# Outer convolution taps of even blocks on ScalarE and GpSimd, of odd blocks on VectorE, with a new order of turns

## The chip, the cores and the metric

The kernel runs on the 8 cores of one Trainium2 chip. Each core computes four of the 32 sequences and holds its own copy of the weights; nothing is exchanged. The time is device microseconds of the slowest core. In the rows PE is TensorE, PEld its weight loads, DVE VectorE, ACT ScalarE, POOL GpSimd and SP the engine that issues most DMAs.

## The reference

Four residual layers over x (32 x 256 x 256, float32), with a context of 77 positions:

```python
x = x + xattn0(layernorm(x), ctx)       # 16 heads of 16
x = x + bit_ffn(layernorm(x))           # the layer that is changed
x = x + xattn1(layernorm(x), ctx)
x = x + moe(layernorm(x))               # 16 experts and a shared one, 4 chosen

def bit_ffn(x):
    h = bit_linear(x, w1)               # activations to 8 bits per row, weights ternary; 256 -> 1024
    h = depthwise_conv1d(h)             # 3 taps along the sequence, zero padded, plus bias
    h = silu(h)
    return bit_linear(h, w2)            # 1024 -> 256
```

For each of the 1024 channels the convolution is w[0] * h[n-1] + w[1] * h[n] + w[2] * h[n+1] + b. The second bit_linear scales each token by the largest magnitude over all 1024 channels, so none of it can start before the last channel is through silu.

## The kernel before

A core's 1024 tokens are two streams of 512 (two sequences each), called 0 and 1. Each stream runs the whole network with its own SBUF arena and four PSUM banks of 128 x 512, A to D, so that one fills the other's waits. `stream_steps` lists the steps of a stream; on every engine a generator per stream (`program`) issues that engine's share of each step and yields between pieces. `merge` (line 389) resumes the two generators in the order that the string of the engine in `TURNS` (line 133) writes out: "0" is a turn of stream 0, "1" of stream 1. Each engine's queue is thus fixed by hand at build time and works in order; between engines only semaphores order the work. An instruction that waits holds back everything behind it on its engine, of both streams.

The feed-forward layer goes over eight blocks m of 128 channels. Its names:

- PE (line 661, step `ffh`): the block's product into bank A for even m, B for odd m (L673, four matmuls of 128x512), and two blocks later the transposes of the finished block into bank C or D (L683).
- ACT, `conv_taps` (line 787): the centre tap with the bias from the bank into `hid` (L792). For even m also the left tap, w[0] * h, into a tap buffer in SBUF (L799). In `ff_silu` (line 801) silu of the block in place (L806), which for even m waits for `conv_ready`, for odd m until bank B is free.
- DVE, `conv_outer` (line 964): for odd m the left tap from the bank onto `hid` (L970) and then the right tap (L974), for even m the right tap alone (L974). Each reads the bank, multiplies and adds. The right tap frees the bank. Then the largest magnitude of the transposed block (L981, `am_block`).
- GpSimd (line 1333): for even m, once the bank is free, the tap buffer is added to `hid` (L1339), which raises `conv_ready`.

The tap buffer has two slots, used in turn by the even blocks. In the queue of ACT the silu of block m stands behind the centre tap of block m + 1.

After the blocks DVE forms the scale of each token (L1182 to L1192, `inv2`), PE spreads it over a bank (L658), DVE multiplies and rounds each block (L1201 and L1212, step `q2`), PE makes the second product (L696, step `w2`), DVE adds it to the residual `xr` (L1219) and takes its statistics (L951, L957, L961 `neg_mean`, L962 `var_eps`). GpSimd makes 1/sqrt (L1282, `rstd`), ACT normalises (L835), PE transposes and makes the query projection of the second attention layer (L573) and then its scores (L592). GpSimd builds block-diagonal keys for it (L1310). Lines L1132 to L1166 are residual and quantisation ahead of the blocks (`xsT_hi` L870 on ACT, `xsT_lo` L1166 on DVE).

## Time and profile before

| | |
|---|---|
| three runs | 366.97, 369.3 and 385.07 us, median 369.3 |
| profiled execution | 367.16 us, span of its slowest core 364.7 us (core 4) |
| spans of the eight cores | 361.7 to 364.7 us |
| busy over the span | PE 91%, DVE 64%, ACT 49%, GpSimd 46% |

The page says 364.3 us for the span and the list of cores 364.7 for the same core. All times below are read from the profiled execution, in us from the start of the span. Shares over the whole span mix stages: the first attention layer ends near 84 us, the feed-forward layer takes the stretch from there to some 134 us, the second attention layer the one to 216 us, and the experts the rest. A release is told from semaphores, so a wait names the engine that came last.

### The profile page before, as it was taken

The numbers are of one execution on the slowest core, as the hardware profiler recorded it, in microseconds if no ns is written. First come the engines' busy times: TensorE is split into PE (matmuls) and PEld (weight loads), VectorE is DVE, ScalarE is ACT, GpSimd is POOL, SyncE is SP. The second block draws the span as 40 slices with busy tenths as digits, with TensorE's granted clock in tenths as the row PEclk, the third lists the DMA queues.
The fourth block names the chain that finished last, engine by engine and source line by source line (L and its number), as shares of the span: only waits on it lengthen the run. The fifth ranks groups of instructions, "written<-read, shape, count | busy, mean of one in ns | idle before, by whom it ended". The sixth has DMA issues, their size and how long they took to land.

```text
span 364.3 us, 5288 instructions; the slowest of 8 cores (361.7 to 364.7 us)
## 1 busy us (share of the span) xinstructions
PE 330.1 (91%) x1924; PEld 270.5 (74%) x1924; DVE 233.9 (64%) x493; ACT 178.2 (49%) x304; POOL 168.4 (46%) x130
## 2 busy tenths in 40 slices
PE   0999999999676868989999989999999999999995
PEld 0756889977465553676889857898888988898885
DVE  1438988677989989887767675344444634555323
ACT  1465346256875414465675562545444444435440
POOL 0197179312221128069000112497556767666781
PEclk9999999999989696999999999999999999999998
DMA  7996100000464000000011503442836155571003
GB/s 138 274 163 140 29 3 0 2 0 2 44 146 140 2 0 1 2 1 3 0 45 43 175 0 120 88 177 53 253 114 235 55 164 153 183 227 69 2 0 115
DMA packets 33444, 30.58 MB, mean 84 GB/s; under 512 B 22354, under 2 KB 25452, under 8 KB 33420
## 3 DMA queue, kind: packets, MB, share of 16 engines
q1 hardware_dynamic: 31620, 27.32, 27.2%
q10 hardware_dynamic: 1800, 2.94, 3.0%
q8 instruction: 15, 0.25, 0.3%
q14 instruction: 9, 0.07, 0.1%
HBM read 28.51 MB, written 1.74 MB: 83 GB/s over the span
## 4 chain that ended last, share of the span: by engine, by line
PE 72%; DVE 17%; ACT 5%; DMA 2%; issue 2%; POOL 1%; DVEq 0%; ACTq 0%; POOLq 0%
PE bank_A L732 13%; PE bank_B L732 12%; PE bank_D L619 8%; PE bank_D L746 7%; PE bank_C L746 7%; PE bank_C L605 4%; PE bank_A L592 4%; PE bank_B L592 4%; PE bank_B L645 2%; DVE arena L974 2%; DMA att_w<-in_att_w 2%; DVE am_block L981 2%; PE bank_D L573 2%; PE bank_C L573 1%; DVE arena L1201 1%
## 5 line engine op out<-in xcount | busy, mean ns | idle before, releaser
L1236 DVE TENSOR_TENSOR w_lo<-raw_w,w_hi 128x768 fp32r<-128x768 f32 x34 | 46.6, 1384 | 45.3 <-ACT w_hi L896 45.3
L1354 POOL TENSOR_TENSOR u_lo<-arena,u_hi 128x512 fp32r<-128x512 f32 x34 | 45.5, 1344 | 29.7 <-ACT u_hi L925 29.5
L1348 POOL TENSOR_TENSOR arena<-arena 128x512 f32<-128x512 f32 x32 | 47.4, 1488 | 22.9 <-ACT arena L916 22.9
L1282 POOL TENSOR_TENSOR rstd<-var_eps,neg_half 128x4 f32<-128x4 f32 x8 | 8.1, 1014 | 94.4 <-DVE var_eps L962 94.4
L925 ACT ACTIVATE u_hi<-arena 128x512 fp32r<-128x512 f32 x34 | 21.2, 629 | 57.8 <-DVE arena L1260 55.6
L766 ACT ACTIVATE arena<-bank_C 128x512 f32<-128x512 f32 (+2 forms) x50 | 25.7, 526 | 45.2 <-PE bank_C L605 40.8
L1260 DVE TENSOR_TENSOR arena<-arena,bank_B 128x512 f32<-128x512 f32 x34 | 22.9, 683 | 33.4 <-POOL arena L1348 21.6
L619 PEld LDWEIGHTS bank_D<-vals,arena 128*128 128x128 f32 (+1 forms) x320 | 38.9, 192 | 2.6 <-DVE arena L1120 1.5
L619 PE MATMUL bank_D<-vals,arena 128*128 128x51 f32 (+3 forms) x320 | 39.2, 269 | 1.2 <-DVE arena L1120 1.2
L896 ACT ACTIVATE w_hi<-raw_w 128x768 fp32r<-128x768 f32 x34 | 28.2, 838 | 5.2 <-PE bank_D L746 5.1
L732 PE MATMUL bank_A<-xmT_hi,w_hi 128*128 128x512 f32 x68 | 27.1, 399 | 0.3 <-ACT arena L916 0.3
L732 PE MATMUL bank_A<-xmT_hi,w_lo 128*128 128x512 f32 x68 | 26.7, 393 | 0.0
L732 PE MATMUL bank_B<-xmT_hi,w_hi 128*128 128x512 f32 x68 | 26.6, 391 | 0.0
L732 PE MATMUL bank_B<-xmT_hi,w_lo 128*128 128x512 f32 x68 | 26.6, 391 | 0.0
L732 PE MATMUL bank_A<-xmT_lo,w_hi 128*128 128x512 f32 x68 | 26.5, 389 | 0.0
L732 PE MATMUL bank_B<-xmT_lo,w_hi 128*128 128x512 f32 x68 | 26.5, 389 | 0.0
L605 PEld LDWEIGHTS bank_C<-ident,arena 128*128 128x128 f32 (+1 forms) x160 | 19.2, 140 | 9.4 <-issue 2.2
L916 ACT ACTIVATE arena<-bank_A 128x512 f32<-128x512 f32 x34 | 19.7, 591 | 12.6 <-PE bank_A L732 12.3
L605 PE MATMUL bank_C<-ident,arena 128*128 128x128 f32 (+1 forms) x160 | 24.5, 275 | 0.3 <-ACT arena L783 0.2
L783 ACT ACTIVATE arena<-arena 128x924 f32<-128x924 f32 (+1 forms) x32 | 21.8, 712 | 4.4 <-DVE arena L1109 4.4
L1339 POOL TENSOR_TENSOR arena<-arena 128x510 f32<-128x510 f32 x8 | 10.3, 1292 | 29.1 <-DVE arena L974 29.1
L592 PE MATMUL bank_A<-arena 128*128 128x308 f32 (+2 forms) x64 | 21.4, 439 | 1.2 <-ACT arena L766 1.0
(172 smaller groups left out, 830.5 us busy)
## 6 DMA issues: line engine op xcount, KB each, us to landing
raw_w<-in_moe_w SPq DMA_DIRECT2D x34, 384.0 KB, 4.7
arena<-comb_rows SPq DMA_DIRECT2D x16, 512.0 KB, 6.2
raw_w<-in_ff_w ACTq DMA_DIRECT2D x4, 512.0 KB, 6.9
att_w<-in_att_w SPq DMA_DIRECT2D x6, 256.0 KB, 4.4
xin<-in_x SPq DMA_DIRECT2D x4, 256.0 KB, 7.2
out<-xr SPq DMA_DIRECT2D x4, 256.0 KB, 2.3
v_rows_scratch<-v_keys SPq DMA_DIRECT2D x4, 154.0 KB
v_rows<-v_rows_scratch SPq DMA_DIRECT2D x8, 72.0 KB, 3.1
```

Of the source, the lines that this page charges most:

```text
L592: mm = nc.tensor.matmul(bank[b][:, (lo - h0) * CTX:(hi - h0) * CTX], st.qT[:, o, t * P:(t + 1) * P], st.kblk[:, seq, o, lo - 8 * o:hi - 8 ...
L605: mm = nc.tensor.transpose(bank["C"][0:n, j * P:(j + 1) * P], st.prob[:, t % 2, r:r + n], ident[:])
L619: mm = nc.tensor.matmul(bank["D"][:, lo * VW:(hi + 1) * VW], st.probT[0:n, i, :], st.vals[0:n, t // (T // NB), c, 0:hi - lo + 1, :].rearra ...
L732: mm = nc.tensor.matmul(bank[b][:], w[:, k, :], x[:, k, :], start=j == 0, stop=j == 3 * KD - 1)
L746: mm = nc.tensor.matmul(st.yb[t // 2][:, t % 2 * D:(t % 2 + 1) * D], u[:, n % 2, t * P:(t + 1) * P], st.w2(w, n), start=n == 0 and j == 0 ...
L766: return nc.scalar.activation(out, src, func, **kw).then_inc(st.bank_free[b], 1)
L783: nc.scalar.activation(part, part, ACT.Exp, scale=HD ** -0.5).then_inc(st.p_ready, 1)
L896: nc.scalar.activation(st.w_hi[:, n % SPLIT_SLOTS, :], st.raw[:, n % RAW_SLOTS, :], ACT.Copy).then_inc(st.hi_ready, 1)
L1236: nc.vector.tensor_tensor(st.w_lo[:, n % SPLIT_SLOTS, :], st.raw[:, n % RAW_SLOTS, :], st.w_hi[:, n % SPLIT_SLOTS, :].bitcast(F32), ALU.su ...
L1260: nc.vector.tensor_tensor(st.m_t[:, n % 2, :], st.m_silu[:, n % 2, :], bank["B"][:], ALU.mult).then_inc(bank_free["B"], 1)
L1348: nc.gpsimd.tensor_tensor(st.m_silu[:, n % 2, :], st.m_silu[:, n % 2, :], st.comb_b[:, c % 2, j, :], ALU.mult).then_inc(st.u_ready, 1)
L1354: nc.gpsimd.tensor_tensor(st.u_lo[:, n % 2, :], st.m_t[:, n % 2, :], st.u_hi[:, n % 2, :].bitcast(F32), ALU.subtract).then_inc(st.ulo_read ...
```

## The change

The right tap of even blocks moves from DVE to ACT (multiplication, into the second slot of the tap buffer) and GpSimd (addition). ACT's third pass now frees bank A. GpSimd makes two additions for each even block, the second after the first is done (new semaphore `left_done`), and raises `conv_ready` after the second. Since both slots serve one block, the left tap of block m waits for `conv_ready` of block m - 2, where it waited for that of block m - 4. DVE has nothing to do for the taps of even blocks; odd blocks stay as they were. The strings of turns are written anew for all five engines.

```diff
 TURNS = {
-    "sp": "01010110001111000001010011001001010110100101011110001110011",
...
+    "sp": "01010100101001011001100010110000111111001001011011010010011",
...
@@ conv_taps, ScalarE
-                if m >= 4:
-                    act.wait_ge(st.conv_ready, m // 2 - 1)
-                nc.scalar.activation(st.tap[:, m // 2 % 2, :, 1:S], h[:, :, 0:S - 1], ACT.Copy, scale=conv_w[:, m, 0:1]).then_inc(st.taps_ready, 1)
+                if m >= 2:
+                    act.wait_ge(st.conv_ready, m // 2)
+                nc.scalar.activation(st.tap[:, 0, :, 1:S], h[:, :, 0:S - 1], ACT.Copy, scale=conv_w[:, m, 0:1]).then_inc(st.taps_ready, 1)
+                nc.scalar.activation(st.tap[:, 1, :, 0:S - 1], h[:, :, 1:S], ACT.Copy, scale=conv_w[:, m, 2:3]).then_inc(st.bank_free[b], 1)
@@ conv_outer, VectorE
-                if m % 2:
-                    st.links.mark(nc.vector.scalar_tensor_tensor(out=h[:, :, 1:S], in0=psum[:, :, 0:S - 1], scalar=conv_w[:, m, 0:1],
-                                                                 in1=h[:, :, 1:S], op0=ALU.mult, op1=ALU.add))
-                    yield
-                    st.links.wait()
+                st.links.mark(nc.vector.scalar_tensor_tensor(out=h[:, :, 1:S], in0=psum[:, :, 0:S - 1], scalar=conv_w[:, m, 0:1],
+                                                             in1=h[:, :, 1:S], op0=ALU.mult, op1=ALU.add))
+                yield
+                st.links.wait()
                 nc.vector.scalar_tensor_tensor(out=h[:, :, 0:S - 1], in0=psum[:, :, 1:S], scalar=conv_w[:, m, 2:3],
                                                in1=h[:, :, 0:S - 1], op0=ALU.mult, op1=ALU.add).then_inc(st.bank_free[b], 1)
@@ step ffh, VectorE
-                            yield from conv_outer(st, m)
+                            if m % 2:
+                                yield from conv_outer(st, m)
@@ step ffh, GpSimd
-                        nc.gpsimd.tensor_tensor(h[:, :, 1:S], h[:, :, 1:S], st.tap[:, m // 2 % 2, :, 1:S], ALU.add).then_inc(st.conv_ready, 1)
+                        nc.gpsimd.tensor_tensor(h[:, :, 1:S], h[:, :, 1:S], st.tap[:, 0, :, 1:S], ALU.add).then_inc(st.left_done, 1)
+                        pool.wait_ge(st.left_done, m // 2 + 1)
+                        nc.gpsimd.tensor_tensor(h[:, :, 0:S - 1], h[:, :, 0:S - 1], st.tap[:, 1, :, 0:S - 1], ALU.add).then_inc(st.conv_ready, 1)
```

Three places show what the turns move. The digit at the end of a name is the stream. The first is ACT in the middle of stream 0's blocks, before, from the silu of its block 3 to the centre tap of its block 7 (L792 centre, L799 left tap, L806 silu, L870 hi copies of stream 1's input):

```order
L806 ACTIVATE arena0<-arena0 128x512
L792 ACTIVATE arena0<-bank_B0,conv_b,conv_w 128x512
L806 ACTIVATE arena0<-arena0 128x512
L792 ACTIVATE arena0<-bank_A0,conv_b,conv_w 128x512
L799 ACTIVATE arena0<-bank_A0,conv_w 128x2x255
L870 ACTIVATE xsT_hi1_55<-bank_A1 128x512
L870 ACTIVATE xsT_hi1_55<-bank_B1 128x512
L806 ACTIVATE arena0<-arena0 128x512
L792 ACTIVATE arena0<-bank_B0,conv_b,conv_w 128x512
```

and now, from the silu of block 2 to that of block 4 (L793 centre, L800 and L801 the two taps, L808 silu, L872 the hi copies):

```order
L808 ACTIVATE arena0<-arena0 128x512
L872 ACTIVATE xsT_hi1_55<-bank_A1 128x512
L872 ACTIVATE xsT_hi1_55<-bank_B1 128x512
L793 ACTIVATE arena0<-bank_A0,conv_b,conv_w 128x512
L800 ACTIVATE arena0<-bank_A0,conv_w 128x2x255
L801 ACTIVATE arena0<-bank_A0,conv_w 128x2x255
L808 ACTIVATE arena0<-arena0 128x512
L793 ACTIVATE arena1<-bank_A1,conv_b,conv_w 128x512
L800 ACTIVATE arena1<-bank_A1,conv_w 128x2x255
L801 ACTIVATE arena1<-bank_A1,conv_w 128x2x255
L793 ACTIVATE arena0<-bank_B0,conv_b,conv_w 128x512
L808 ACTIVATE arena0<-arena0 128x512
```

The hi copies stood behind the left tap of stream 0's block 6 and now stand ahead of the centre tap of its block 4. Behind block 4's taps and the silu of block 3, three passes of stream 1's block 0 come before the centre of block 5. The second is DVE at the end of the layer, where stream 0's statistics lead to its next layer, before:

```order
L1219 SCALAR_TENSOR_TENSOR xr0<-bank_B0,dq20,xr0 128x256 x2
L1182 TENSOR_REDUCE am21<-am_block1 128x4
L951 BN_STATS stats0<-xr0 128x6 x2
L1185 TENSOR_SCALAR am21<-am21 128x4
L957 BN_AGGR mv0<-stats0 128x2 x4
L1188 TENSOR_SCALAR dq21<-am21,wdeq 128x4
L1189 RECIPROCAL inv21<-am21 128x4
L961 TENSOR_SCALAR neg_mean0<-mv0 128x4
L962 TENSOR_SCALAR var_eps0<-mv0 128x4
L1192 TENSOR_SCALAR inv21<-inv21 128x4
L1201 TENSOR_TENSOR arena1<-arena1,bank_D1 128x512 x2
L1212 TENSOR_SCALAR arena1<-arena1 128x512
```

and now (L1203 product with the scale, L1214 rounding, L1221 residual):

```order
L1221 SCALAR_TENSOR_TENSOR xr0<-bank_B0,dq20,xr0 128x256 x2
L1203 TENSOR_TENSOR arena1<-arena1,bank_D1 128x512 x2
L1214 TENSOR_SCALAR arena1<-arena1 128x512
L953 BN_STATS stats0<-xr0 128x6 x2
L1203 TENSOR_TENSOR arena1<-arena1,bank_D1 128x512
L959 BN_AGGR mv0<-stats0 128x2 x4
L1214 TENSOR_SCALAR arena1<-arena1 128x512
L1203 TENSOR_TENSOR arena1<-arena1,bank_D1 128x512
L1214 TENSOR_SCALAR arena1<-arena1 128x512
L1203 TENSOR_TENSOR arena1<-arena1,bank_D1 128x512
L963 TENSOR_SCALAR neg_mean0<-mv0 128x4
L964 TENSOR_SCALAR var_eps0<-mv0 128x4
```

Stream 0's `neg_mean0` and `var_eps0` stood ahead of all scaling of stream 1; now five products and three roundings of stream 1 stand ahead of them. The third is PE behind the last transposes of stream 0's input (`xn0`) for the second attention layer, before:

```order
L509 MATMUL bank_A0<-ident,xn0 128x128
L509 MATMUL bank_B0<-ident,xn0 128x128
L573 MATMUL bank_D0<-arena0,att_w 128x512 x2
L573 MATMUL bank_C0<-arena0,att_w 128x512 x2
L592 MATMUL bank_A0<-arena0 128x462
L592 MATMUL bank_B0<-arena0 128x154
L592 MATMUL bank_B0<-arena0 128x308
L696 MATMUL bank_A1<-ff_w2,arena1 128x256 x16
```

and now (L697 second product, L574 query projection, L593 scores):

```order
L510 MATMUL bank_B0<-ident,xn0 128x128
L697 MATMUL bank_A1<-ff_w2,arena1 128x256 x8
L574 MATMUL bank_D0<-arena0,att_w 128x512 x2
L574 MATMUL bank_C0<-arena0,att_w 128x512 x2
L697 MATMUL bank_A1<-ff_w2,arena1 128x256 x8
L593 MATMUL bank_A0<-arena0 128x462
L593 MATMUL bank_B0<-arena0 128x154
L593 MATMUL bank_B0<-arena0 128x308
L697 MATMUL bank_B1<-ff_w2,arena1 128x256 x16
```

Eight of the 32 second products of stream 1 moved ahead of stream 0's query projection and eight behind it, ahead of the scores; the sixteen of bank B1 stand together now.

## Rows read from the trace of the kernel before

**Rows 1.** The page: the span in 40 slices of 9.1 us, busy tenths and granted clock.
```profile
PE   0999999999676868989999989999999999999995
...
DVE  1438988677989989887767675344444634555323
...
PEclk9999999999989696999999999999999999999998
```

**Rows 2.** Stretches of core 4: start:end, length, busy us of each engine (x instructions), clock, DMA.
```profile
84.00:134.00 50.00, 36.48 (x200) 26.92 (x199) 47.22 (x108) 31.25 (x51) 11.57 (x10) 0.97 0.30 61
134.00:146.70 12.70, 10.10 (x25) 4.79 (x25) 9.98 (x17) 4.54 (x8) 9.11 (x8) 0.60 0.00 1
146.70:216.00 69.30, 66.70 (x432) 53.68 (x433) 53.29 (x127) 40.23 (x72) 16.87 (x14) 1.00 0.11 35
216.00:365.00 149.00, 143.67 (x830) 125.18 (x828) 68.24 (x102) 63.90 (x102) 92.25 (x66) 1.00 0.40 123
```

**Rows 3.** The chain of waits from 84 to 134 us: shares by line, then pieces (start, us, what).
```profile
by line: DVE arena L974 19.5%; DVE am_block L981 14.4%; DVE arena L1201 9.7%; DVE arena L970 7.9%; DVE arena L1212 5.4%; DVE xsT_lo L1166 5.0%; PE bank_A L673 4.7%; ACT arena L792 4.5%; ACT arena L799 3.5%; issue 3.4%; DVE stats L951 2.7%; 
...
107.09 0.58 ACT arena L799
...
111.92 0.65 DVE arena L974
...
114.80 0.60 DVE arena L1201
115.39 0.34 DVE arena L1212
```

**Rows 4.** Groups of instructions from 84 to 134 us: busy us, mean ns, idle before them.
```profile
L1339 POOL TENSOR_TENSOR arena<-arena 128x510 f32<-128x510 f32 x8 | 10.4, 1294 | 27.9 <-DVE arena L974 27.9
...
L974 DVE SCALAR_TENSOR_TENSOR arena<-bank_A,conv_w,arena 128x510 f32<-128x510 f32 x8 | 6.0, 744 | 1.7 <-ACT arena L799 1.7
...
L799 ACT ACTIVATE arena<-bank_A,conv_w 128x510 f32<-128x510 f32 x8 | 5.4, 678 | 0.0
...
L1212 DVE TENSOR_SCALAR arena<-arena 128x512 bf16<-128x512 f32 x8 | 3.3, 418 | 0.0
```

**Rows 5.** Timeline of GpSimd, ACT and DVE, blocks 4 and 6 of stream 0: start, us, instruction.
```profile
99.61 1.30 POOL L1339 TENSOR_TENSOR arena<-arena 128x510 f32<-128x510 f32 x1 [2.77 <-DVE arena L974]
100.94 0.63 ACT L806 ACTIVATE arena<-arena 128x512 f32<-128x512 f32 x1 [0.99 <-POOL arena L1339]
101.47 0.76 ACT L792 ACTIVATE arena<-bank_A,conv_b,conv_w 128x512 f32<-128x512 f32 x1
102.14 0.68 ACT L799 ACTIVATE arena<-bank_A,conv_w 128x510 f32<-128x510 f32 x1
102.85 0.75 DVE L974 SCALAR_TENSOR_TENSOR arena<-bank_A,conv_w,arena 128x510 f32<-128x510 f32 x1 [0.54 <-ACT arena L799]
103.68 1.26 POOL L1339 TENSOR_TENSOR arena<-arena 128x510 f32<-128x510 f32 x1 [2.77 <-DVE arena L974]
```

**Rows 6.** Timeline at the change to the second attention layer, DVE and PE.
```profile
133.87 0.17 DVE L962 TENSOR_SCALAR var_eps<-mv 128x4 f32<-128x4 f32 x1
...
139.27 3.75 PE L573 MATMUL bank_D<-arena,att_w 128*128 128x512 f32 x4 [1.01 <-ACT arena L766]
...
142.81 3.07 PE L573 MATMUL bank_C<-arena,att_w 128*128 128x512 f32 x4
```

**Rows 7.** Groups of instructions of DVE from 134 to 147 us.
```profile
L1212 DVE TENSOR_SCALAR arena<-arena 128x512 bf16<-128x512 f32 x7 | 5.6, 794 | 0.0
```

**Rows 8.** Timeline of PE at 19, 148 and 162 us.
```profile
18.79 1.88 PE L573 MATMUL bank_D<-arena,att_w 128*128 128x512 f32 x4
...
148.32 1.91 PE L696 MATMUL bank_A<-ff_w,arena 128*128 128x256 bf16 x16
...
162.00 1.11 PE L619 MATMUL bank_D<-vals,arena 128*128 128x51 f32 x8 [1.23 <-DVE arena L1120]
```

**Rows 9.** Waits from 84 to 134 us: us in total, times, longest.
```profile
POOL arena L1339 <- DVE arena L974: 27.9, 8, 7.2
```

More of the change, by code:

```diff
@@ L133 @@
 TURNS = {
-    "sp": "01010110001111000001010011001001010110100101011110001110011",
-    "pe": "0010100100110011010101101000110010011100000000100100101101100001100100000110100110111011111111101100"
-           "1100000000010010100110111111111001011010000011010100000000000001000110010100010001110111101110110011"
-           "1101110100110111101100111111111011000010010111010110000001010100101101101001110001110111110101001011"
-           "0000101010011001101101001011011100011110011",
-    "act": "0000110011101001101001010010010101010001010010101111011101000100001000000100001001111111111111111100"
-           "0000000000001011000011001011010111100101111011011101111110100101001100100101000011010010101010110011"
-           "1001011111001101110010000101101001100011111000110011010011000000000010111111111111",
@@ L142 @@
-    "dve": "0000111100000001111101000100010100010000101010000000001011100101011001100010011000011101000001011100"
-           "0011110001111110001010100010001000001001000010110000010010100011101000101011101111010101010111111111"
-           "1111111101000101001010001010000000000000011101101011110111111100101111001111010111101100011110111100"
-           "0000000000001111111111111110000001101001110001011101101101100010110100101010110101010110000000000000"
+    "sp": "01010100101001011001100010110000111111001001011011010010011",
@@ new lines @@
+    "pe": "0100100100110010110010000011010101011000010001000100011001101010100101000110100111110011111111101100"
+           "1100001000101000110100111101111110010010100100110000000001001010010100010010110111110000111101001111"
+           "0111101000110100101101011111111011000010010101101100010101100110111000001001110101010101010111101101"
+           "1101100010010010000101011110010100111110011",
+    "act": "0000110011101000110010100100110010000100101101011111010111000100001010010010010100100111111111111100"
+           "0000000101100010100001101101101101010011110101001101111110100101000110011100001001111101000010010101"
+           "0101001111010111110111010001001010110100000011110001100110000000000011111111111111",
@@ L146 @@
+    "dve": "0001101100000001011100011100000001000010010001110000001101001011100011001000111000101101000001011100"
+           "0001111011001111110101011000000001110000001101000011100100010011001001000000111110111110011101011110"
+           "1111111111000010011110000000000000111001111001011010011110111001110111001101011001110100011110111100"
+           "0000000000001111111111111101000100111010000111010011011110101101001010010010110001101110000000000000"
            "00000000000111111111111111111111111",
-    "pool": "0101010010000000001000011110001111001000000110101001011001011011101011010010011010110011010110010010"
-           "0000000111111011111",
+    "pool": "0101001001000000001000101110001011101000100011101011000100110101010111101101000101000101011001100110"
+           "0000000011111111111",
@@ L363, in __init__ @@
                 self.s_ready = own_sem("s_ready")
+                self.left_done = own_sem("left_done")
                 self.sc2_ready, self.q2_ready, self.mhi_ready = own_sem("sc2_ready"), own_sem("q2_ready"), own_sem("mhi_ready")
```

## Prediction, made before the changed kernel had run

> **What bounds the kernel now.** I read the page first [rows 1]. PE is at 9 in nearly all of the 40 slices; in the eleventh to sixteenth (91 to 146 us) it stands at 6 to 8, where DVE stands at 8 and 9 and the granted clock falls to 0.6 in two slices. So the feed-forward stage is where PE is not the bound. The stretches then give sizes [rows 2]: from 84 to 134 us PE is busy 36.5 of 50 us and DVE 47.2, so DVE has 2.8 us idle in the whole stage; from 134 to 146.7 us the granted clock is 0.60; from 146.7 us on PE is busy 66.7 of 69.3 us and then 143.7 of 149. The work that PE has after the stage is fixed, so the end moves with the moment at which PE gets the second attention layer's work, less whatever was already done. The chain of waits inside 84 to 134 us confirms it [rows 3]: it consists almost wholly of DVE lines, L974 (the right tap) first with 19.5%.
>
> The groups of the stage give prices [rows 4]: L974 takes 0.74 us (sixteen times, eight of them for even blocks), an ACT tap (L799) 0.68, a GpSimd add (L1339) 1.29. Back to back the pieces of the chain show what each costs its queue: a DVE tap 0.66, an ACT tap 0.58, DVE's product with the scale (L1201) 0.60 and its rounding (L1212) 0.34 us [rows 3].
>
> **The change, part by part.** *Removed:* eight L974 on DVE, 8 x 0.66 = 5.3 us of its queue. *Added:* eight ACT taps, 8 x 0.58 = 4.6 us, on an engine busy 31.3 of 50 us [rows 2], and eight GpSimd adds, 8 x 1.29 = 10.3 us, on one busy 11.6 of 50. By busy time both have room. By latency they have not. The timeline of stream 0's blocks 4 and 6 shows the ring [rows 5]: add of block 4 at 99.61 and its silu at 100.94, then of block 6 the centre at 101.47, the left tap at 102.14, DVE's right tap at 102.85 and the add at 103.68. One even block to the next takes 4.07 us, and each link starts within 0.1 us of the one before it. The change takes DVE's 0.75 out of this ring and puts in 0.58 (right tap on ACT) and 1.29 + 0.08 (a second add that waits for the first, the 0.08 being the start lag seen in the ring): 4.07 - 0.78 + 0.58 + 1.37 = 5.2 us. The bank is freed earlier by ACT, but what follows in the ring is the add, not the bank. Both tap slots now belong to one block, so a left tap waits for both adds of the block two before; since the silu of that block stands ahead of it in ACT's queue and waits for the same adds, this wait costs nothing.
>
> *Order inside the stage.* I walked the new queues from 84 us with the durations above. Queued behind ACT's waiting silus now are, for stream 0's block 4, both hi copies of stream 1's input (2 x 0.49), and ahead of its block 6 all three ACT passes of stream 1's block 0; on GpSimd the two adds of that block (2.6 us) stand ahead of block 6's. Stream 0's silus of blocks 0, 2, 4, 6 come at 93.2, 98.4, 104.7, 111.3 instead of 92.7, 96.9, 100.9, 105.0. DVE's waits become 2.0 us near 88 us (no even tap to do), 0.9 near 99 (hi copies), 2.9 from 102 to 105 (centre of block 5, behind the taps on ACT), 0.7 near 109 and 1.0 near 112 (silu of block 6), and 0.6 in shorter ones: 8.1 us idle against 2.8. That is 5.3 us more, just what the removed taps were worth. So I take the stage's DVE queue to be no shorter. Its bounds: -5.3 us if all these waits are covered, 0 by the walk, and +3.5 if the ring's 1.17 us were paid in each of stream 0's three cycles with nothing back.
>
> *Order at its end.* DVE's neg_mean0 and var_eps0, which start stream 0's next layer, stood right behind the maxima of stream 1; now five products (0.60 each) and three roundings (0.34 each) of stream 1's scaling stand ahead of them, 4.0 us, and three roundings fewer of the rest are left. DVE also has to be done with stream 1's last maximum, about 1.9 us later than before by the walk. So var_eps0 comes at 139.8 instead of 133.87 [rows 6]. From there rstd, shift and normalisation take the same path. On PE eight of stream 1's second products now stand ahead of stream 0's query projection, and they wait for all of stream 1's roundings, which the walk has done at 144.9. The projection starts at 145.1 instead of 139.27 [rows 6]: **+5.8 us**. Bounds: -5.3 (all of DVE's gain arrives) and +7.5.
>
> GpSimd's double load has another price. The rounding takes 0.42 us from start to end in the stage [rows 4] and 0.79 between 134 and 147 us, while GpSimd builds its blocks [rows 7]. With 20.7 instead of 10.4 us of adds in the stage some of stream 0's eight roundings will meet one; three or four by the walk, 0.4 us each. I count 0 in the sum, since a rounding that waits there mostly shortens a DVE wait, and 1.5 as its upper end. The Trainium skill, "SBUF — State Buffer", section "Who interferes with whom", says that a two-port VectorE operation and a GpSimd one exclude each other for a whole instruction; the trace's 0.79 against 0.42 agrees. By that rule each met rounding could wait up to a full add, 1.29 us, which for four would be 5 us and not 1.5.
>
> *What is given back.* Behind the projection PE had 32 short products of stream 1 still to do (sixteen take 1.91 us); sixteen now run in the gaps ahead of the first score: **-1.8 us** [rows 8]. DVE has no sums and statistics of stream 1 between the scores any more, and PE's wait of 1.23 us at 162.0 us for DVE [rows 8] should go: **-1.2 us**. In the new order stream 1's attention begins one tile earlier; PE has only 2.6 us idle from 146.7 to 216 us [rows 2], so from none to 1.4 us more could come back. I take none. The expert stage keeps its work, and its reordered turns meet a PE that is busy without a gap. At the front one keys product moves ahead of a values product; both wait for loads that land together, so 0, within 0.5 either way.
>
> **Sum.** +5.8 - 1.8 - 1.2 = +2.8 us on the profiled execution, which took 367.16 us (span 364.7, the rest is around it): **370.0 us**. That execution lies 2.1 us under the median of the three runs (369.3) and beside the lowest (366.97). The clock is an open term: the projection ran at 3.75 and 3.07 us where four such products take 1.88 at the high level (2.4 GHz) [rows 8], as PE had idled before. If PE idles longer now it is likely the same; a full clock there would give 3 us back, and a longer stretch at 1.2 GHz costs as much.
>
> **Rivals.** *A: DVE's relief arrives.* For it speaks that DVE is 94% busy and heads the chain [rows 2, 3]; against it the ring of [rows 5], in which DVE was on time. GpSimd's adds waited 27.9 us for DVE's taps, once for 7.2 [rows 9], the longest in stream 1's half: there the ring has slack. Then 367.2 - 5.3 = 361.9 us. The Trainium skill's "Perfetto Trace Analysis", section "Optimizing Scalar/DVE Operations", says that offloading from a saturated VectorE to ScalarE or even GpSimd may make sense, and warns that it might not between GpSimd and VectorE; the first half is this rival, and 94% is saturated. *B: the two cancel.* DVE's idle grows by about half of my 5.3, which brings the projection to 142.5, +3.2; less the same 1.8 and 1.2 that is +0.2: 367.4 us, 1.5 either way. For it: the walk adds up many small lags over 50 us, and half a microsecond at each of the five waits is enough. Against it: queues are in order, so nothing can be drawn into a gap. *C: slower by 2%.* Mechanism: stream 1's eight products ahead of the query projection hold PE until DVE's roundings are done, and GpSimd's block building, which starts right behind rstd0, meets those roundings (0.79 instead of 0.42 us each, five of them, 1.9 us). It decides when var_eps0 comes after about 140 us; then the projection starts at 147, +7.7, and with nothing given back but the 1.8 plus 1.5 of slowed roundings in the stage it is 367.2 + 7.7 + 1.5 - 1.8 = 374.6 us. For it: the order rows on PE. Against it: DVE's short operations start sooner if the stage ends sooner.
>
> **How the numbers follow.** Forecast 0.42, A 0.20, B 0.24, C 0.14. 2% of 367.2 is 7.3 us, about what a measurement of this kernel can tell from no change. A alone does not reach it (361.9 against 359.9); only with 2 us from the clock on top does it, a quarter of A: 0.05 faster. C lies at the border (374.5): 0.12 slower. The rest, 0.83, is within 2%. The range takes in A at its point and C up to its own: 362 to 375.5.
>
> **What would show it.** Right: in the new profile GpSimd's adds of one stream lie 5.2 us apart where stream 0 runs alone, DVE's idle from 84 to 134 us is 7 to 9 us, its longest wait is for the centre of block 5, the projection starts near 145 us and PE's wait at 162 us is gone. Wrong: DVE still idle under 4 us in the stage and the projection at or before 139 us (A), or silus of stream 0's block 6 before 108 us, since then the ring is not what paces it. A projection after 146.5 us with PE waiting for L1214's roundings is C.

## The result and the profile after

The changed kernel takes 376.45 us, median of three runs (lowest 376.29, highest 393.61), against 369.3 before. The ratio is 1.021, with a 95% interval of 1.016 to 1.027, so it is slower, and the interval leaves open whether by a little less or more than 2%. The profiled execution took 376.29 us with a span of 373.4 us on its slowest core. In some executions of most kernels some cores run at a lower clock and the time is 384 us or more; the ratios, times and medians here leave such executions out, and since e3 had no other, it is told by the six undisturbed cores of its profiled execution.

The forecast was 370.0 us, +2.8, in a range up to 375.5. The outcome is 1 us outside that range, and +8.7 in span. The page of the changed kernel, busy tenths in 40 slices (PE, DVE, granted clock):

```profile
PE   0899999989587571989999989999999999999995
...
DVE  2437986675958999496877665643244353444523
...
PEclk9999999998989988899999999999999999999998
```

Against [rows 1], PE's dip ends in a slice with only 1 tenth, from 140 to 149 us, and DVE has dropped to 5 in the tenth and twelfth slices (84 to 93 and 103 to 112 us), where it stood at 7 and 8. The stretches of the same core (core 7):

```profile
84.00:134.00 50.00, 36.37 (x180) 27.01 (x180) 38.62 (x79) 35.51 (x59) 21.64 (x18) 0.93 0.29 61
...
225.00:374.00 149.00, 143.25 (x825) 124.42 (x822) 63.36 (x94) 62.98 (x102) 93.52 (x66) 0.99 0.39 123
```

In [rows 2] DVE was busy 47.2 of the 50 us; now 38.6, so 11.4 us idle instead of 2.8. The last 149 us are what they were, 143.3 us of PE against 143.7. So the loss is made before 225 us. Chain and groups of 84 to 134 us:

```profile
by line: DVE arena L1203 9.7%; ACT arena L793 8.3%; DVE am_block L982 7.4%; DVE arena L1214 6.0%; PE bank_A L674 5.3%; PE bank_B L646 5.3%; DVE arena L971 5.3%; DVE xn L1162 5.1%; PE bank_B L674 4.2%; ACT xn L837 4.2%; ACT arena L808 4.2%; 
```

```profile
L1343 POOL TENSOR_TENSOR arena<-arena 128x510 f32<-128x510 f32 x8 | 10.3, 1282 | 0.6
...
L1341 POOL TENSOR_TENSOR arena<-arena 128x510 f32<-128x510 f32 x8 | 10.3, 1281 | 16.4 <-ACT arena L801 16.4
...
L808 ACT ACTIVATE arena<-arena 128x512 f32<-128x512 f32 x15 | 9.3, 650 | 4.1 <-POOL arena L1343 4.1
...
L971 DVE SCALAR_TENSOR_TENSOR arena<-bank_B,conv_w,arena 128x510 f32<-128x510 f32 x8 | 5.9, 743 | 5.8 <-ACT arena L793 5.8
...
L801 ACT ACTIVATE arena<-bank_A,conv_w 128x510 f32<-128x510 f32 x8 | 5.6, 698 | 0.0
```

Where the right tap headed the chain of [rows 3] with 19.5%, no line has 10% now, and ScalarE's centre tap (L793) is second. Of [rows 4], the prices are as forecast: ACT tap 0.70 us, adds 1.28 each, back to back. DVE now waits for ScalarE's centre tap 5.8 us in total. The end of the stage, DVE then PE, answers to [rows 6] and to the last of [rows 8]:

```profile
145.91 0.17 DVE L964 TENSOR_SCALAR var_eps<-mv 128x4 f32<-128x4 f32 x1
```

```profile
148.42 0.45 PE L510 MATMUL bank_A<-ident,xn 128*128 128x128 f32 x1 [7.54 <-ACT xn L837]
...
150.29 1.99 PE L697 MATMUL bank_A<-ff_w,arena 128*128 128x256 bf16 x8
152.08 2.30 PE L574 MATMUL bank_D<-arena,att_w 128*128 128x512 f32 x4
154.22 1.88 PE L574 MATMUL bank_C<-arena,att_w 128*128 128x512 f32 x4
...
163.24 0.66 PE L606 MATMUL bank_C<-ident,arena 128*128 128x128 f32 x4 [1.50 <-ACT arena L784]
```

var_eps0 is 12.0 us later on this core and the query projection 12.8 us. PE's wait of 1.23 us at 162 us is gone, but a wait of 1.50 us for an exponential stands in its place. The two cores compared are not equal at the start, so for all kernels I took medians over the eight cores (six in e3), from the profiled execution of each. "Input" is the first hi copy of stream 0's input, "scale" DVE's first product of stream 0 with its scale, "stats" var_eps0, "query" the projection's first product, "score" the first product of the scores. "To end" is counted from the query on, and the two columns behind it split it at the score. "DVE idle" is the sum of the printed waits between input and scale (from 84 us on, without the wait of the scale's own product), "excess" what the printed 512-column roundings up to var_eps0 took beyond 0.33 us each and 0.08 for a group. They are eight roundings in the old order of the end, and eleven in the new one (changed, e2, e10):

```
kernel    input  to scale  to stats  to query  to end   to score  then    span    DVE idle  excess
before    83.75     29.35     20.70      5.40  223.42       5.18  218.44  363.55      2.84    0.08
changed   84.49     36.73     22.92      6.18  221.35       4.77  216.63  372.30      9.84    1.04
e1        83.98     32.77     21.90      5.40  224.55       6.43  218.03  368.90      8.30    2.55
e2        84.28     44.62     23.37      6.18  221.18       4.58  216.57  380.30     14.12    0.74
e3        84.75     36.02     19.24      5.26  227.84       4.45  223.35  373.35      9.57    1.02
e4        84.44     29.78     21.84      5.40  223.61       5.30  218.49  365.55      3.84    2.48
e5        84.48     32.80     20.88      5.39  224.69       6.73  218.35  368.10      9.38    1.35
e6        84.05     31.47     21.18      5.40  224.24       6.25  218.16  366.20      7.77    1.83
e7        84.34     31.52     19.98      5.40  224.34       6.28  218.10  365.55      8.28    0.64
e8        84.38     36.51     19.19      5.25  223.07       4.45  218.62  368.10      9.59    1.03
e9        83.98     28.90     20.01      5.40  224.07       5.98  218.00  362.65      3.76    0.65
e10       83.90     32.77     26.80      6.17  221.88       5.33  216.53  371.45      8.29    2.56
```

Between the cores of one kernel "input", "to scale" and "to end" differ by 1 to 3 us, the others by some tenths. Orders differ in how much of stream 1's work stands ahead of the scale, so "to scale" and "to stats" are to be read apart only between kernels of one order (before, e1, e4 to e7, e9, e10), and as a sum otherwise. From input to stats it is 50.1 us before and 59.7 after. Medians of parts need not add up to that of the span; here they miss it by up to 0.9 us. A kernel's median span also differs between its executions: 24 of the kernel before gave 362.8 to 365.0 us (median 364.0, so the profiled one is a low one), four of e1 368.4 to 368.9, two of the changed kernel 372.3 and 372.8. By these medians e1 is 4.6 us over the kernel before and the changed kernel 8.5.

The part "to score" is mostly the granted clock. The projection's first four products, on core 1 of the kernel before, core 0 of e1 and core 0 of e8:

```profile
138.69 1.96 PE L573 MATMUL bank_D<-arena,att_w 128*128 128x512 f32 x4 [1.11 <-ACT arena L766]
```

```profile
144.16 3.75 PE L574 MATMUL bank_D<-arena,att_w 128*128 128x512 f32 x4 [1.01 <-ACT arena L767]
```

```profile
144.08 1.95 PE L574 MATMUL bank_D<-arena,att_w 128*128 128x512 f32 x4 [1.11 <-ACT arena L767]
```

PE had waited about 1 us for ScalarE ahead of each. 3.75 us is the time at the lower level (1.2 GHz), twice the 1.88 at the high one (2.4 GHz). In the kernel before four cores took 1.96 us and four 3.40 to 3.75, in e1 all eight 3.55 to 3.75, in e8 all eight 1.95 or 1.96, and in the changed kernel, where no wait stands ahead of them, all eight 2.10 to 2.32. So up to 2 us of a difference between two kernels can be the clock at this one place. What decides the level there is not shown.

### The profile page after: what moved, and what is told of

Read it like the earlier page. It is cut to its first block, busy times and chain, and to the rows that moved or that the text cites. A ratio compares the mean times of both kernels' runs of the same rounds, so it can differ in the third digit from the quotient of the medians.

```text
span 373.4 us, 5296 instructions; the slowest of 8 cores (369.6 to 373.4 us)
## 1 busy us (share of the span) xinstructions
PE 331.6 (89%) x1924; PEld 271.3 (73%) x1924; DVE 224.8 (60%) x485; ACT 182.7 (49%) x312; POOL 179.7 (48%) x138
## 4 chain that ended last, share of the span: by engine, by line
PE 66%; DVE 15%; ACT 7%; POOL 6%; DMA 3%; issue 2%; SPq 0%; DVEq 0%; ACTq 0%; POOLq 0%
PE bank_B L733 9%; PE bank_A L733 9%; PE bank_D L620 8%; PE bank_C L747 5%; PE bank_D L747 5%; PE bank_A L593 4%; PE bank_C L606 4%; PE bank_B L593 4%; DMA ctxT<-in_ctxT 3%; PE bank_B L646 3%; POOL u_lo L1358 2%; POOL arena L1352 2%; DVE arena L1203 2%; PE bank_D L574 2%; PE bank_C L574 2%
## 5 line engine op out<-in xcount | busy, mean ns | idle before, releaser
L1358 POOL TENSOR_TENSOR u_lo<-arena,u_hi 128x512 fp32r<-128x512 f32 x34 | 48.2, 1422 | 30.4 <-ACT u_hi L927 30.4
L1238 DVE TENSOR_TENSOR w_lo<-raw_w,w_hi 128x768 fp32r<-128x768 f32 x34 | 39.5, 1166 | 31.5 <-ACT w_hi L898 31.3
L1352 POOL TENSOR_TENSOR arena<-arena 128x512 f32<-128x512 f32 x32 | 46.0, 1446 | 21.1 <-ACT arena L918 16.5
L593 PE MATMUL bank_A<-arena 128*128 128x308 f32 (+2 forms) x64 | 20.8, 435 | 0.4 <-DVE arena L1110 0.4
L593 PE MATMUL bank_B<-arena 128*128 128x308 f32 (+2 forms) x64 | 20.9, 434 | 0.0
```

Source lines behind the costliest of these rows:

```text
L593: mm = nc.tensor.matmul(bank[b][:, (lo - h0) * CTX:(hi - h0) * CTX], st.qT[:, o, t * P:(t + 1) * P], st.kblk[:, seq, o, lo - 8 * o:hi - 8 ...
L1238: nc.vector.tensor_tensor(st.w_lo[:, n % SPLIT_SLOTS, :], st.raw[:, n % RAW_SLOTS, :], st.w_hi[:, n % SPLIT_SLOTS, :].bitcast(F32), ALU.su ...
L1352: nc.gpsimd.tensor_tensor(st.m_silu[:, n % 2, :], st.m_silu[:, n % 2, :], st.comb_b[:, c % 2, j, :], ALU.mult).then_inc(st.u_ready, 1)
L1358: nc.gpsimd.tensor_tensor(st.u_lo[:, n % 2, :], st.m_t[:, n % 2, :], st.u_hi[:, n % 2, :].bitcast(F32), ALU.subtract).then_inc(st.ulo_read ...
```

## The experiments

**Code or order.** Theory R was that the changed taps cost the time by the longer ring of even blocks, theory O that the new order of turns at the stage's end does. The turns of before and after have the same number for each engine and stream, so code and order can be exchanged.

e1, the changed code with the order of before:

```diff
 (changed code)
-TURNS of the changed kernel
+TURNS of the kernel before
```

> The changed convolution code in the order of turns of the kernel before. Theory R (the ring of even blocks through two GpSimd adds costs the time): 372 to 377 us, about +3 to +8 on the kernel before, with DVE idle 8 us or more between 84 and 134 us and GpSimd's adds of stream 0 at least 5.2 us apart. Theory O (the order of turns at the stage's end costs it): no slower than the kernel before, 362 to 368 us, since DVE has 5.3 us less to do. Theory F (both are needed, the new order was made for the new code): slower than the changed kernel, above 378 us.

Measured: 371.8 us, ratio 1.012 (1.009 to 1.016), +5.35 us in span (4.6 over all executions), of which 1.2 is the slow clock at the projection. That is 0.2 us under theory R's range, with the idle time and the adds that it named; F is out, and so is O as the whole cause (what the new end costs is measured below). GpSimd's first adds lie 5.2 to 5.4 us apart, in stream 0's half and in stream 1's, where [rows 5] had 4.07 and [rows 9] waits of up to 7.2 us. Adds on core 2:

```profile
95.65 1.28 POOL L1341 TENSOR_TENSOR arena<-arena 128x510 f32<-128x510 f32 x1 [3.75 <-ACT arena L801]
97.00 1.27 POOL L1343 TENSOR_TENSOR arena<-arena 128x510 f32<-128x510 f32 x1
100.84 1.27 POOL L1341 TENSOR_TENSOR arena<-arena 128x510 f32<-128x510 f32 x1 [2.56 <-ACT arena L801]
...
121.90 1.29 POOL L1341 TENSOR_TENSOR arena<-arena 128x510 f32<-128x510 f32 x1 [2.56 <-ACT arena L801]
...
127.18 1.28 POOL L1341 TENSOR_TENSOR arena<-arena 128x510 f32<-128x510 f32 x1 [2.56 <-ACT arena L801]
128.54 1.33 POOL L1343 TENSOR_TENSOR arena<-arena 128x510 f32<-128x510 f32 x1
```

From 95.65 to 100.84 it is 5.19 us, and from 121.90 to 127.18 5.28. But DVE has hardly a wait after 116.6 us on this core, so in stream 1's half it is DVE that paces. There it had two right taps less to do (1.3 us) and still took 1.2 us longer than before (21.90 against 20.70), since its roundings became slower:

```profile
123.99 0.91 DVE L1214 TENSOR_SCALAR arena<-arena 128x512 bf16<-128x512 f32 x1
...
127.33 1.41 DVE L1214 TENSOR_SCALAR arena<-arena 128x512 bf16<-128x512 f32 x1
```

The eight roundings took 2.5 us more than in the kernel before, nearly all of it in four of them; -1.3 and +2.5 are the 1.2.

e2, the code of before with the changed order:

```diff
 (code of the kernel before)
-TURNS of the kernel before
+TURNS of the changed kernel
```

> The code of the kernel before in the changed kernel's order of turns. Theory R: 366 to 370 us, the order by itself moves var_eps0 later by 4 us and gives back 3. Theory O: 373 to 377 us, the whole loss. Theory F: 372 us or more, since DVE's right taps of even blocks now stand in turns that were placed for a queue without them.

Measured: 383.8 us, ratio 1.043 (1.040 to 1.046). That is more than any theory gave but F, which set no upper end. The waits on core 2 from 84 to 134 us show much of the reason:

```profile
DVE arena L974 <- ACT arena L799: 9.8, 5, 3.6
```

In the new order DVE's turns for even blocks come early, since in the changed code nothing is left to do in them. With a right tap in them DVE waits five times for ScalarE, 9.8 us in all; once, 3.0 us, this is ahead of stream 1's first statistics. The order only suits the changed code.

**The order at the stage's end.** e3 restored it on DVE and PE only, up to the next attention layer's second score tile:

```diff
-dve: changed[0:435]
+dve: changed[0:182] + before[182:227] + changed[227:]
-pe:  changed[0:343]
+pe:  changed[0:139] + before[139:156] + changed[156:]
```

> The changed kernel, with only the turns at the stage's end as before: on DVE from stream 1's last maximum to stream 0's second score tile, on PE from stream 0's transposes for the query projection to the first scores. Stream 0's neg_mean and var_eps then stand ahead of most of stream 1's scaling, and stream 1's eight second products behind the query projection. Theory O: back to 367 to 370 us, 6 to 9 under the changed kernel. Theory R: 373 to 376 us, var_eps0 3 to 4 us earlier, of which the 1.8 us of products and the 1.2 us wait are lost again, so no more than 2 us under the changed kernel.

Measured: the six cores ended at 372.3 to 375.0 us, where the changed kernel's cores end at 369.6 to 373.4, so neither theory's gain came. var_eps0 and the query projection came 4.4 and 5.3 us earlier, more than expected, and all of it was lost again behind them (227.8 us from the query to the end instead of 221.4). The restored part hands over to an attention layer in another order, so I did not take this run as a test of the end alone, and restored all turns from there on:

```diff
+dve: changed[0:182] + before[182:]
+pe:  changed[0:139] + before[139:]
+act: changed[0:98]  + before[98:]
+pool: changed[0:27] + before[27:]
+sp:  before
```

> The changed kernel with every turn from the stage's end on as before, on all engines (e3 restored only a part, and its attention layer then stood in two orders). The start and the stage keep the changed order. If the new order inside the stage costs nothing against the old one (its var_eps0 lay 55.1 us behind stream 1's first input copies in e3, 54.8 in e1): 371 to 373 us, as e1_code_alone. If the stage's new order costs time: 374 us or more. If the new end gives back what it costs, this is within 1 us of the changed kernel, 375 to 376 us.

Measured: 373.1 us, a single execution, with a median span of 368.1: 4.2 us under the changed kernel. Its complement, e10, has start and stage in the old order and all turns from the same points on in the new one:

```diff
+dve: before[0:182] + changed[182:]
+pe:  before[0:139] + changed[139:]
+act: before[0:98]  + changed[98:]
+pool: before[0:27] + changed[27:]
+sp:  changed
```

> The changed code; start and stage in the old order of turns (as e1_code_alone), every turn from the stage's end on in the changed order: the complement of e8_end_as_before. If the parts add up, the new end costs what separates the changed kernel from e8 (spans of the cores 372.3 and 368.1, medians), 4.2 us: 375 to 376.5 us, with var_eps0 some 4 us later behind stream 1's first maxima than in e1 and 2 us given back behind the query projection. If the new end is only bad behind the new stage: 371 to 373 us.

Measured: 374.8 and 375.2 us, median span 371.45, 2.6 us over e1. So by span the new end costs 2.6 us behind the old stage and 4.2 behind the new one. In e10 "to stats" is 4.9 us longer than in e1 and "to query" 0.8, and 2.7 come back behind the query: 1.1 by the clock at the projection, since e1's was slow, and 1.5 behind the score. Against e8, whose projection was at the high level on all cores, the changed kernel loses 0.3 by the clock. By the sum of the parts the two prices are 3.0 and 3.2 us, so it is not shown that they differ. The stage's own new order, with the changed code, costs 1.0 us from input to stats (55.7 us in e8 against 54.7 in e1). That e8's span is 0.8 us less all the same is the clock: "to score" is 2.0 us shorter.

**What the changed code costs.** Theory P was the latency of the second add in the ring, theory Q GpSimd's streaming beside DVE's roundings. e5, e6 and e7 are e1 with one thing changed or taken out, e9 is e7 with one more thing out, and all four leave out the right tap of even blocks. e5 keeps the ring's length, with two small operations in place of the add:

```diff
-gpsimd.tensor_tensor(h[:, :, 0:S-1], h[:, :, 0:S-1], tap[:, 1, :, 0:S-1], add) -> conv_ready
+gpsimd.tensor_tensor(tap[:, 1, 0, 0:T], ones[:, 0:T], neg_half, pow)           -> tiny_done
+pool.wait_ge(tiny_done, m // 2 + 1)
+gpsimd.tensor_tensor(tap[:, 1, 1, 0:T], ones[:, 0:T], neg_half, mult)          -> conv_ready
```

> As e1_code_alone (changed code, old order), but GpSimd's second add of each even block is replaced by a power and a product of 128x4 elements, some 1.3 us together by the rows of rstd and shift (1.01 and 0.20 us with 0.08 between): the ring stays about 5.2 us long, GpSimd no longer streams over 510 columns in it (the right tap of even blocks is left out of the sum). Theory P (the loss is the ring's latency): as e1_code_alone, 371 to 372.5 us. Theory Q (the part of the loss in stream 1's half is DVE's roundings, slowed by GpSimd's second adds, 2.5 us by e1's trace): 368.5 to 370 us, roundings at 0.34 to 0.42 us except where the first add meets them.

Measured: 371.6 and 372.0 us, ratio 1.011 (1.007 to 1.015), within error of e1. By time that is theory P, and theory Q's range is missed; the parts say more. The roundings' excess fell from 2.55 to 1.35 us and "to stats" by 1.02, as theory Q has it, but for 1.2 us and not for 2.5: the first adds meet the roundings too. "To scale" did not move, although two roundings of stream 1's input, which had met second adds in e1 and lost 1.3 us together, lost nothing here: behind each stands a wait of DVE for ScalarE, and a slower rounding only shortens it.

e6 moves the second add out of the ring and keeps GpSimd busy:

```diff
-first add -> left_done;  wait;  second add into h -> conv_ready
+first add -> conv_ready;  second add within tap[:, 1] -> left_done
+act: wait_ge(left_done, m // 2) ahead of the right tap, m >= 2
```

> As e1_code_alone, but the second add runs behind the signal for the silu, on the tap's own tile (the right tap of even blocks is left out of the sum): GpSimd is as busy as in e1, the ring is 3.9 us instead of 5.2. Theory P: the whole stretch of the stage goes, 362 to 366 us, since DVE keeps the 5.3 us that it was relieved of. Theory Q: 366.5 to 369 us, the 3.4 us ahead of stream 0's scaling go and the slowed roundings stay.

Measured: 370.3 us, ratio 1.006 (1.004 to 1.009): above theory Q's range, and far above P's 362 to 366. Of the 3.4 us ahead of the scale only 1.3 went. e7 has no second add at all:

```diff
-first add -> left_done;  wait;  second add into h -> conv_ready
+first add -> conv_ready
```

> As e1_code_alone, but without the second add (the right tap of even blocks is left out of the sum): neither the ring's latency nor GpSimd's streaming. Both theories: under the kernel before, 361 to 365 us, its distance to e6 is the price of the port (Theory Q: 2 to 3 us; Theory P: under 1 us).

Measured: 367.9 to 370.0 us, ratio 1.003 (1.001 to 1.005). Both theories were wrong here: with the second add out of the ring and its streaming gone, and 5.3 us of taps off DVE, the kernel is still no faster than before. It is 1.6 us under e6, between the two prices of the port. Its waits (core 1, 84 to 134 us):

```profile
DVE arena L971 <- ACT arena L793: 4.4, 4, 2.1
DVE xsT_lo L1167 <- ACT xsT_hi L872: 2.3, 2, 1.2
```

DVE waits for ScalarE, which hardly waits itself: from 92 to 107 us it is busy 14.60 of 15 us on core 1 of e7 (fourth busy column; 13.7 to 14.6 on the eight cores), where core 1 of the kernel before had 12.79 (12.7 to 13.5):

```profile
92.00:107.00 15.00, 9.72 (x52) 6.79 (x51) 11.99 (x28) 14.60 (x25) 3.81 (x3) 1.00 0.36 34
```

```profile
92.00:107.00 15.00, 11.05 (x61) 8.28 (x62) 14.24 (x30) 12.79 (x23) 3.84 (x3) 1.00 0.45 44
```

In e1, where ScalarE waits for the second adds, it is busy only 12.4 to 12.6 us of these 15. That made a third theory, S, that ScalarE's own queue bounds stream 0's half. e9 takes ScalarE's right tap out of e7 (the left tap then frees the bank):

```diff
-scalar.activation(tap[:, 0], h[:, :, 0:S-1], Copy, scale=w0) -> taps_ready
-scalar.activation(tap[:, 1], h[:, :, 1:S],   Copy, scale=w2) -> bank_free
+scalar.activation(tap[:, 0], h[:, :, 0:S-1], Copy, scale=w0) -> bank_free
```

> As e7_no_second_add, and ScalarE's pass for the right tap of even blocks is gone too, so that this tap is on no engine: DVE and GpSimd do what they do in e7, ScalarE what it did in the kernel before (the right tap of even blocks is left out). In e7 DVE still waited 8.3 us ahead of stream 0's scaling, with ScalarE's queue nearly without gaps from 92 to 107 us. Theory S (ScalarE's own queue is the next bound, each added pass of 0.57 us stands in the way): 2 to 4 us under e7, 363 to 365.5 us, scaling of stream 0 about 2 us earlier. Rival (DVE's waits have other causes: the loads and transposes of stream 1's input, the table load): as e7, 367 to 368.5 us.

Measured: 365.5 to 367.7 us, ratio 0.996 (0.994 to 0.998). The median of 366.9 us lies between the ranges of theory S and its rival, since both started from a lower value for e7; against e7 it is 1.9 us less, and 2.9 by the profiled spans. Scaling begins 2.6 us earlier, and DVE's idle falls from 8.28 to 3.76 us. So theory S has the mechanism: in stream 0's half four added passes at 0.57 us, 2.3 us, go nearly whole into the end. The bank that comes free earlier was not tested apart from the pass. The same run shows what DVE's relief was worth: with the eight right taps on no engine, 5.3 us of DVE's queue, it is 1.1 us from input to stats in this order of turns, 0.9 us by the median span and 1.4 us (0.6 to 2.2) by the ratio. Whether another order would take more of it was not run.

**The new taps only where the ring had slack.** e4 uses them in stream 1 alone, with the order of before:

```diff
+if st.g == 0: (taps, add and slots of the kernel before)
+else:         (the changed taps and adds)
```

> Kernel before, with the new taps in stream 1's four even blocks alone and the order of turns of before. In stream 1's half the GpSimd adds waited for DVE by up to 7.2 us in the kernel before, so the ring has slack there. Theory R (only a ring without slack costs): 365 to 367.5 us, four right taps of 0.66 us less on DVE, 2.6 us before losses. Rival (GpSimd's longer adds slow DVE's two-port operations, or the silus of stream 1 come late as well): 369 us or more.

Measured: 369.6 and 370.9 us, ratio 1.006 (1.004 to 1.009). The rival has it. Behind the scale, "to stats" is 1.1 us longer: the roundings' 2.4 us take more than the two right taps gave there (1.3). Ahead of it two more taps are gone and "to scale" is 0.4 longer all the same, with 1.0 us more of waits. No mixture that I ran beats the kernel before.

## Why the prediction was wrong

The sum had three terms: +1.9 us for the stage, +4.0 for the order at its end, -3.0 given back. The direction and the term for the end's order held; the term for the stage failed, and what is given back was less.

*What bounds the kernel.* Half right. DVE headed the chain of [rows 3] and was 94% busy, but its lines there sum to 65%, not to almost the whole, and e9 shows that 5.3 us less of it give back about 1. The walk was right that the relief turns to idle time (8.1 us forecast, 8.3 in e1, 9.8 by the median of the changed kernel). Of its signs the longest wait came as named (the centre of block 5, 2.9 us forecast, 3.85 on core 7); the adds of stream 0 lay 6.0 to 8.2 us apart on core 7 and not 5.2, and the projection started at 150.5 us by the medians and not near 145.

*The ring.* In the old order (e1) its length was right, 5.2 us, with its links at the forecast prices. As a cause it was not the only one: moving the second add out of it (e6 against e1) is worth 1.3 us ahead of the scale, and the 2.1 us left over against the kernel before go only with ScalarE's added pass (e9). No run takes the pass out and keeps the second add, so the split of the 3.4 us holds for this sequence of removals. The working costed the ACT taps as beside other work ("by busy time both have room"), from 31.3 busy us of 50; in the 15 us that mattered ScalarE was at 85%, and without the second add it went to 91 to 97% (e7).

*The stage, +1.9 us.* This is the step that failed. The code alone makes it +4.6 us (input to stats, e1 against before). In e1 3.4 us of it come ahead of stream 0's scale, and behind it 1.2, which are 2.5 of slowed roundings less 1.3 of taps. The term for roundings that meet GpSimd's adds was set at 0 with an upper end of 1.5, because a rounding there "mostly shortens a DVE wait". In stream 1's half, where these roundings stand, DVE has no waits that a slower rounding could shorten. The count was right (four of eight met an add), the price too low: three lost some 0.5 us and one 1.0, instead of 0.4 each.

In the kernel as changed these roundings lost only 1.0 us, since its order keeps most of them clear of adds. What the working left out there are the four roundings of stream 1's input. They lose 1.3 us in e1, where a wait swallows it, and 1.5 in the changed kernel, where it is not swallowed: the new order puts the hi copies of this input ahead of stream 0's block 4 on ScalarE. Core 7:

```profile
98.33 1.62 DVE L1162 TENSOR_SCALAR xn<-xn,dq 128x256 f32<-128x256 f32 x2
...
100.48 0.82 DVE L1162 TENSOR_SCALAR xn<-xn,dq 128x256 f32<-128x256 f32 x1
```

```profile
102.78 0.60 ACT L872 ACTIVATE xsT_hi<-bank_A 128x512 fp32r<-128x512 f32 x1 [0.97 <-PE bank_A L510]
```

One such rounding takes 0.34 us where no add runs. PE's transposes wait for them, and the copies for PE. Counted from the first hi copy of stream 0, the walk had the silus of blocks 0, 2, 4 and 6 at 9.4, 14.6, 20.9 and 27.5 us. Cores 1, 3 and 6 have 9.3, 14.5, 21.9 and 28.4: right up to block 2, then 1 us late. On the other five block 4 is at 23.4 to 24.1, and "to scale" 1.5 to 2.2 us longer. On exactly these five PE's products for block 4 ran at the lower clock, 0.63 us for one, and on cores 1, 3 and 6 at the high one, 0.39 us. Core 7 (granted clock 0.50 in these two us) and core 1 (1.00):

```profile
103.18 0.63 PE L674 MATMUL bank_A<-xsT_lo,w_hi 128*128 128x512 f32 x1
```

```profile
100.65 0.39 PE L674 MATMUL bank_A<-xsT_hi,w_hi 128*128 128x512 f32 x1
```

So a further 1.5 to 2.2 us on those cores go with the lower clock. This reading is of traces alone; no run separates the slowed input roundings from the order, and what lowers the clock is not shown.

By the Trainium skill, "SBUF — State Buffer", "Who interferes with whom", the exclusion lasts a whole instruction. The trace agrees: the rounding at 127.33 us in e1 took 1.41 for 0.42 us, and ended 0.3 us behind the add of 127.18. What the prediction put by that rule at up to 5 us for four came to 2.5.

*The end of the stage, +4.0 us.* The mechanism was right and the size short: 4.9 us (e10 against e1). The 4.0 counted five products and three roundings, and on core 0 of e10 these take 4.0. The other 0.9 is in the short operations of stream 1's scale. In e1 the statistics of stream 0 stand between them and they add 0.4 us; in e10 they run one behind the other from 136.3 us to the statistics, 1.0 us, behind a gap of 0.3 ahead of the last maximum:

```profile
135.69 0.69 DVE L982 TENSOR_REDUCE am_block<-bank_D 128x4 f32<-128x512 f32 x1 [0.21 <-PE bank_D L684]
136.50 0.18 DVE L1184 TENSOR_REDUCE am<-am_block 128x4 f32<-128x32 f32 x1
...
137.34 0.75 DVE L953 BATCH_NORM_STATS2 stats<-xr 128x6 f32<-128x256 f32 x2
```

A further 0.8 us stands between statistics and query: the eight second products run on PE between transposes and projection in 1.99 us, where PE had waited 1.01 for ScalarE's copies. The forecast had them wait for the roundings, which they did not.

*What is given back, 3.0 us.* 2.7 in e10, 2.1 in the changed kernel. The 1.8 for products done early fits: behind the score the changed kernel takes 1.8 us less than the kernel before. The 1.2 for PE's wait does not hold: the wait went and one of 1.50 us came. The clock, which the prediction had left open, gives the rest. On the two slowest cores, which the forecast was for, it is much: the projection took 2.30 and 1.88 us against 3.75 and 3.07 in [rows 6], 2.6 us less, behind 8 transposes and 8 products without a gap. By the medians "to score" is only 0.4 us shorter, since four cores of the kernel before had the high level already. So the clock hid part of the miss: without the 2.6 us the 8.7 would have been 11.3, by my estimate.

*The start.* 0 was forecast within 0.5; it is 0.7 us by the medians, and 0.2 in e1. On the profiled core it is 2.2, an unlucky core: its first weights landed at 9.9 us, where those of core 4 before had landed at 7.2. How much of the 0.5 us between them belongs to the moved keys product is not settled.

*Rivals.* C had the right direction, and with 374.6 us the nearest time, but part of that is luck: of its reasons late statistics and slowed roundings hold, products that wait for roundings do not, and its projection at 147 us is 3.5 short of the medians' 150.5. A is refuted for this order of turns by e9, which has DVE's relief without the moved work and stays about 1 us from before. B's cancelling does not occur.

The account of +8.7 us in span, by steps that each have a run: code +5.35 (e1), the stage's order and start -0.8 (e8 against e1), the end's order +4.2 (changed against e8). In the other sequence it is +5.35, +2.55 (e10), +0.85. In these steps the clock at the projection is +1.2, -2.0 and +0.3, and in the other sequence +1.2, -1.1 and -0.6. Since what sets it is not shown, no step is known to better than about 1 us.

## What to carry to other kernels

An engine at 94% that heads the chain is not yet a bound: run the kernel once with the work on no engine, and see what that is worth, before moving it to another (here about 1 of 5.3 us). Read the receiver's load in the few microseconds where it is waited for, not over the stage: ScalarE was at 63% over 50 us and at 85% in the 15 that counted. And an order of turns belongs to its code: each of the four mixtures of two codes and two orders has to be timed before a gain or loss is put down to one of them. And look at every core: a clock that differs at one place, on some cores, can be as large as the effect (here up to 2 us).

## What the runs showed of the hardware that was not expected

What slows DVE's roundings is GpSimd's adds over 510 columns, not GpSimd's being busy as such. In e5 (core 4) a rounding beside an add took 1.07 us, and one beside the power of 128x4 elements kept its time:

```profile
122.71 1.07 DVE L1215 TENSOR_SCALAR arena<-arena 128x512 bf16<-128x512 f32 x1
124.30 0.41 DVE L1215 TENSOR_SCALAR arena<-arena 128x512 bf16<-128x512 f32 x1
```

```profile
122.22 1.27 POOL L1342 TENSOR_TENSOR arena<-arena 128x510 f32<-128x510 f32 x1 [2.56 <-ACT arena L802]
123.58 1.18 POOL L1344 TENSOR_TENSOR arena<-ones,neg_half 128x4 f32<-128x4 f32 x1
```

Here it is the power that was longer, 1.18 us against 1.02 where no rounding ran. DVE's taps, products and maxima, which read a bank, kept their time from 84 to 134 us in all runs (0.74, 0.68 and 0.68 us) beside the same adds.

The granted clock at one place can come out alike on all eight cores of a kernel and unlike in the next: the projection's first four products took 3.55 to 3.75 us on every core of e1 and 1.95 or 1.96 on every core of e8, behind waits of 1.0 and 1.1 us, and on the cores of the kernel before both occur.
